# The sum over the experts of a mixture-of-experts layer: its adds on VectorE instead of GpSimd

## The diff under test

The function `add` and the step that calls it go from GpSimd's block to VectorE's. The operation, its operands, its place in the list of steps and its semaphores stay the same.

```diff
@@ GpSimd
                 if st == "norm":
                     normalise(xres[:, b, :, :], f_mv, f_var, f_rstd, f_norm[:, :, :], f_ln, f_pow, f_normed, g)
-                if isinstance(st, tuple) and st[0] == "add":
-                    add(g, st[1])
-
-            def add(g, e):
-                pool.wait_ge(f_scaled, E * g + e + 1)
-                if e >= 2:
-                    pool.wait_ge(f_added, (E - 1) * g + e - 1)
-                nc.gpsimd.tensor_tensor(y_sum[:, :], y_sum[:, :], y_part[:, e % 2, :], ALU.add).then_inc(f_added, 1)
@@ VectorE
+            def add(g, e):
+                dve.wait_ge(f_scaled, E * g + e + 1)
+                if e >= 2:
+                    dve.wait_ge(f_added, (E - 1) * g + e - 1)
+                nc.vector.tensor_tensor(y_sum[:, :], y_sum[:, :], y_part[:, e % 2, :], ALU.add).then_inc(f_added, 1)
+
             def step_f(st, g, b, r, w, side):
...
                 if isinstance(st, tuple) and st[0] == "scale":
                     scale(g, st[1])
+                if isinstance(st, tuple) and st[0] == "add":
+                    add(g, st[1])
```

## What the kernel has to compute

```python
def ffn(x, W_gate, W1, b1, W2, b2):            # E = 8 experts, K = 2, H = 512
    gate = einsum('bsd,de->bse', x, W_gate)
    kth = top_k(gate, K)[0][..., -1:]
    mask = softmax(where(gate >= kth, gate, -inf), axis=-1)
    h = relu(einsum('bsd,edh->bseh', x, W1) + b1)
    y = einsum('bseh,ehd->bsed', h, W2) + b2
    return (y * mask[..., None]).mean(axis=-2)

x = x + 0.5 * ffn(layernorm(x))
x = x + mixer(layernorm(x))     # state = exp(dt*a)*state + dt*b*u, 256 channels x 16 states
x = x + 0.5 * ffn(layernorm(x))
```

## Where the time went without the edit

| what | value |
|---|---|
| median of 3 runs | 722.68 us (722.44 to 722.77) |
| profiled execution, span | 719.5 us |
| PE busy | 597.8 us (83%) |
| DVE (VectorE) busy | 560.1 us (78%) |
| ACT busy | 339.4 us (47%) |
| POOL (GpSimd) busy | 335.0 us (47%) |
| DVE busy from 160 to 270 us | 109.25 of 110 us |
| DVE busy from 480 to 590 us | 109.37 of 110 us |
| DVE busy from 360 to 430 us | 45.15 of 70 us |
| expert adds from 110 to 660 us | 38 of 56 |

### One profiled run, no edit

How to read it: one execution, slowest core, us unless ns; L and a number is a source line. 1 busy time by engine, 2 the same in 40 slices (tenths; PEclk the granted TensorE clock), 3 DMA queues, 4 the chain that set the end, 5 groups by cost and what they waited for, 6 DMA issues and landing times.

```text
span 719.5 us, 6644 instructions
## 1 busy us (share of the span) xinstructions
PE 597.8 (83%) x1729; PEld 327.3 (45%) x1729; DVE 560.1 (78%) x629; ACT 339.4 (47%) x520; POOL 335.0 (47%) x170
## 2 busy tenths in 40 slices
PE   4999998888787876876999987887788668769996
PEld 3666644444433543433665543443354324436663
DVE  2352649999999999999536599999999999993111
ACT  3554676344645434333246843454654334324442
POOL 1042423465475753465633155744668445546022
PEclk9999999699988967889899988988888878889999
DMA  8600301000000003000003101000000030000400
GB/s 256 184 2 0 118 0 61 30 30 0 1 1 0 0 1 118 0 0 1 0 3 117 60 21 38 0 0 1 0 0 0 0 118 0 0 0 0 163 0 15
DMA packets 16188, 24.10 MB, mean 33 GB/s; under 512 B 2214, under 2 KB 10844, under 8 KB 16156
## 3 DMA queue, kind: packets, MB, share of 16 engines
q1 hardware_dynamic: 16156, 23.76, 10.0%
HBM read 22.58 MB, written 1.18 MB: 33 GB/s over the span
## 4 chain that ended last, share of the span: by engine, by line
DVE 32%; PE 22%; issue 8%; ACT 1%; DVEq 1%; POOLq 0%; POOL 0%; ACTq 0%
DVE state L819 19%; PE ye_ps L545 9%; PE z_ps L586 8%; DVE read L827 5%; DVE inject L777 4%; PE c_ps L602 2%; DVE y_part L709 1%; DVE dtu L811 1%; PE b_ps L602 1%; PE ms_ps L656 1%; PE ms_ps L619 0%; DVE u L799 0%; DVE xres L770 0%; DVE dt L807 0%; PE fs_ps L565 0%
## 5 line engine op out<-in xcount | busy, mean ns | idle before, releaser
L457 ACT ACTIVATE hid<-z_ps,vec_cols 128x512 f32<-128x512 f32 x256 | 174.2, 685 | 264.0 <-PE z_ps L586 262.8
L545 PE MATMUL ye_ps<-hid,w 128*128 128x512 f32 x512 | 283.9, 642 | 1.3 <-DVE y_sum L709 1.2
L403 POOL TENSOR_TENSOR y_ssm<-y_ssm,read 128x1024 f32<-128x1024 f32 x64 | 177.4, 2771 | 221.8 <-DVE read L827 221.8
L819 DVE TENSOR_TENSOR_SCAN state<-decay,inject 128x512 f32<-128x512 f32 x128 | 262.5, 2089 | 0.3
L586 PE MATMUL z_ps<-f_xhi,w_hi 128*128 128x512 f32 x256 | 177.3, 693 | 1.1 <-ACT f_xhi L434 1.1
L392 POOL TENSOR_TENSOR y_sum<-y_sum,y_part 128x512 f32<-128x512 f32 x56 | 96.1, 1716 | 114.3 <-DVE y_part L709 113.9
L545 PEld LDWEIGHTS ye_ps<-hid,w 128*128 128x128 f32 x512 | 105.6, 207 | 32.8 <-issue 6.1
L586 PE MATMUL z_ps<-f_xlo,w_hi 128*128 128x512 f32 x256 | 110.5, 432 | 2.6 <-DVE f_xlo L724 2.6
L586 PE MATMUL z_ps<-f_xhi,w_lo 128*128 128x512 f32 x256 | 110.1, 430 | 0.0
L467 ACT ACTIVATE decay<-dt,a_neg 128x512 f32<-128x512 f32 x128 | 85.0, 712 | 20.0 <-DVE state L819 17.9
L602 PE MATMUL b_ps<-bc,spread 64*128 64x512 f32 x64 | 35.5, 554 | 70.4 <-DVE inject L777 70.3
(11 more groups left out here) (97 smaller groups left out, 377.0 us busy)
## 6 DMA issues: line engine op xcount, KB each, us to landing
mask_bc<-mask_dram SPq DMA_DIRECT2D x32, 512.0 KB, 4.9
w<-in_L_ffn_W_dram SPq DMA_DIRECT2D x4, 512.0 KB, 6.9
xres<-in_L_attn_x_dram SPq DMA_DIRECT2D x4, 256.0 KB, 6.3
decay<-in_L_ffn_W_dram SPq DMA_DIRECT2D x4, 256.0 KB, 4.0
inject<-in_L_ffn_W_dram SPq DMA_DIRECT2D x4, 256.0 KB, 6.6
out_dram<-xres SPq DMA_DIRECT2D x4, 256.0 KB, 7.6
state<-in_L_attn_in_proj_w_dram SPq DMA_DIRECT2D x1, 256.0 KB
outp_sb<-n_L_attn_out_proj_w_dram SPq DMA_DIRECT2D x1, 128.0 KB
```

Of the source, the lines that this page charges most:

```text
L403: nc.gpsimd.tensor_tensor(y_ssm[:, :, :], y_ssm[:, :, :], read[:, st % 2, :, :], ALU.add)\
L457: nc.scalar.activation(hid[:, st % NHB, :], z_ps[st % 2][:, :], ACT.Relu, bias=vec_cols[:, st:st + 1]).then_inc(f_relu, 1)
L545: nc.tensor.matmul(ye_ps[e % 2][:, :], w2[:, e, ht, :], hid[:, i % NHB, :], start=(ht == 0), stop=(ht == HT - 1)).then_inc(f_down, 1)
L819: nc.vector.tensor_tensor_scan(state[:, st % 2, h, :], decay[:, st % 2, h, :], inject[:, st % 2, h, :], 0.0, ALU.mult, ALU.add).then_inc(m ...
```

## Expected

VectorE was taken to bound the kernel between 110 and 660 us. 18 us added against 22 us returned gives back about 4 us, and ends of passes 2 us: 717.0 us expected, between 711.0 and 723.0.

## Timing with the edit

Change in run time: +0.51%.

| what | before | after |
|---|---|---|
| median of 7 runs | 722.44 us (721.38 to 722.84) | 724.93 us (723.79 to 728.05) |
| time of the execution profiled after | not shown | 727.42 us |
| profiled execution, span | 719.5 us | 725.6 us |
| DVE busy | 560.1 us | 577.2 us |
| POOL busy | 335.0 us | 241.0 us |

The ratio after to before is 1.0051, with a 95% interval of 1.0032 to 1.0069: the change made the kernel slower by half a per cent. 717.0 us had been forecast. The execution that was profiled is one of the slower ones of after, 2.5 us above the median; the last experiment shows one thing that sets it apart.

The account below looks back on a forecast made before the run.

Parts of the forecast that it names:

- GpSimd's adds cost VectorE more than they seem to: Among the scans, six of eight GpSimd adds cost VectorE about 1.05 us: 0.79 in the mean, 22 for 28.
- The price of an add on VectorE: Among the scans, each of 28 adds moved to VectorE costs 0.65 us there: 18 us added.
- The exchange at the other places: Among the scans, 22 us come back for 18 us spent on VectorE's adds: about 4 us less.
- The ends of passes: Where a pass ends, VectorE's add saves some 0.6 us, in about three places and at program end: 2 us.
- The other side: Half the adds among scans cost VectorE anything, 15 us back for 18, pass ends nothing: 726 us; slower had chance 0.15.

Follow-up runs that it names:

- the last experiment: The kernel after, unchanged, measured once more on the same chip as the run with two adds behind `u` and `dt`: 725.0 us, ratio 1.0044.

## Afterwards

### Why the prediction was wrong

**That GpSimd's adds cost VectorE more than they seem to: right.** The forecast took from the trace before that scans and GpSimd's adds exclude each other, that about three adds in four among the scans cost VectorE 1.05 us, and that with the ends of passes some 24 us would come back. With each add, still on GpSimd, cut to one of its 512 columns the kernel took 699.2 us, 23.0 us less than before. This agrees with the Trainium skill, "SBUF — State Buffer", section "Who interferes with whom": an instruction of VectorE with two SBUF inputs contends with one of GpSimd that reads SBUF. In the traces a pair of scans takes 2.3 us alone and 4.4 us beside GpSimd's add of 1024 columns, while the two operations of a state with an operand in PSUM (`inject` and `read`) keep their 1.2 us.

**The price of an add on VectorE: this is the step that failed.** The forecast put it at 0.65 us, its own duration, for each of 28 adds among the scans, and at nothing for the others: 18 us. Against the kernel with the one-column adds the 56 adds on VectorE cost 724.93 - 699.2 = 25.7 us, or somewhat more, as the short adds still cost something. So instead of some 6 us less it became 2.5 us more. The forecast priced the instruction and not its place in the order: it did not ask what GpSimd's waiting operation would do once an add came between two instructions of VectorE.

**The main cause of the slowdown is one add in each iteration of the loop, the one directly ahead of `dt`.** `dt` is VectorE's first operation for the next mixer's states, and it reads two SBUF tiles. Before, it followed the last `read` of the mixer ahead at once, took 1.22 us, and GpSimd's add of that `read` to `y_ssm` waited. With the expert's add between the two, GpSimd gets in behind it, and `dt` takes 3.39 us; a `read` a little later waits 1.03 us for TensorE. From the one `read` to the mixer's residual it is 16.55 us instead of 13.38, and 16.98 instead of 13.29 in the second iteration. With this add and the one ahead of `u` (the mixer's input, also formed from two SBUF tiles) back on GpSimd, 4 of 56 in all, and all others on VectorE, the kernel took 719.8 us, faster than before at a ratio of 0.9968 (0.9955 to 0.998); the two stretches of `dt` were 5.6 us shorter than with all adds on VectorE. With these 4 alone on VectorE it took 726.4 us (ratio 1.0060, 1.0043 to 1.0076), no less than with the whole change. With all adds on VectorE and these 4 behind `u` and `dt` instead of ahead, it took 721.4 us where the changed kernel, measured beside it, took 725.0. The engine's load is the same in those two, so the place makes the difference.

**The exchange at the other places: right in its mechanism, a little too good in its size.** Where GpSimd's add had held up scans, the exchange won 0.42 us, as 1.02 for 0.60 us had promised; where it had run beside readers of PSUM it lost 0.60. With only six adds of an iteration moved, chosen for having held up VectorE, the kernel took 716.8 us (ratio 0.993). An add that stands directly behind its scale starts 0.87 us after it, where 0.66 is the rule, so it costs 0.2 us more than was put down. And `dt` is not the only such place. `f_xlo`, which forms the low part of the next pass's input from two SBUF tiles, takes 2.82 us instead of 0.68 behind an add; at two of its four places among the scans the exchange lost 1.0 us each (from the `read` ahead to the next `inject` 7.2 us before, 8.2 after), at the other two it won 0.46. No run put the two losing adds back by themselves, so their share of the time is read from the traces alone.

**The ends of passes: too much was expected.** 2 us were forecast from four places. From the last scale to the last residual of the program it was 2.84 us before and is 2.22 after: 0.6 us. Inside the loop one end shows 0.37 us from scale to residual, but its scale came 0.33 us later behind `f_xlo`, and nothing was left.

**The other side.** The forecast's way to a slower time was that only half of the adds on GpSimd had cost VectorE anything, with 726 us. That the measured time lies near it is luck: the give-back came, and the price of the adds on VectorE was higher. The Trainium skill, "Perfetto Trace Analysis", section "Optimizing Scalar/DVE Operations", says that moving work between GpSimd and VectorE might not help, since they share a read port. For all adds the runs agree (724.93 for 722.44 us); for the six chosen ones in each iteration it did help (716.8 for 722.2 us).

### What to carry to other kernels

Where operations of two engines exclude each other, as those of GpSimd and those of VectorE with two SBUF inputs do here, an operation that is moved from one to the other is not priced by its duration: look at each of its places, which waiting operation of the other engine gets in behind it, and whether the next instruction there is one that it excludes. Instructions with an operand in PSUM are where GpSimd's work was free here (`inject` and `read` took 1.2 us with and without it). Moving the operations at the places where they hurt was worth 5.4 us here, and moving all of them cost 2.5.

### What the runs showed of the hardware that was not expected

An operation of GpSimd that waits for one of VectorE with two SBUF inputs to end does not always run next, when VectorE has another such operation ready: behind the add, `u` ran first at 499.57 us in one execution (1.22 us, GpSimd's add 4.93) and second at 500.63 us in another (3.38 us, GpSimd's 2.75), with the same order of instructions. At `dt` GpSimd was first in both iterations of both traces of the changed kernel (3.4 us). What decides it was not tried.
